# x kept on chip up to the feed-forward part, the bias added behind the second norm, scans and row squares at other places of the cross rounds

### Which function is being tuned?

```python
x = x + xattn(layernorm(x), ctx)     # 16 heads of 64; q = xn @ Wq.T; k, v = split(ctx @ Wkv.T); causal softmax; @ Wout.T
x = x + attn(layernorm(x))           # qkv = xn @ w_qkv + b_qkv; one key and one value head for 16 query heads; causal; @ w_fc + b_fc
x = x + ffn(layernorm(x))            # h = relu(xn @ ternary(W_fc).T)**2; rms_norm(h) @ ternary(W_proj).T
```

### What does the change do?

x gets a place of its own (xs), so that the second load, the store behind the first addition and the third load go away; the store behind the second addition stays. The bias is loaded earlier and added in four parts behind the second norm, ahead of all scaling of ternary weights. Block 2 of w_qkv is loaded ahead of the copy of k to the upper partitions (kdup). In the cross rounds, the scans move to the start of ScalarE's round, the squares of context and value weights in round 1 move behind the weights' high parts and behind the values, and the sums for the scales are made within rounds 2 and 7. ScalarE runs a one-element Exp behind the second norm. The sum of the probabilities and their division are parted, with the low part of the output between them. The scratch tiles move with x. The core of the diff, with engine names in place of line numbers:

```diff
@@ addresses @@
+        spent = at("spent", CX + 16736, [P, 1], F32)
...
-        junk = at("junk", XT + 36864, [P, KD, P], F32)
+        junk = at("junk", SCR + 16384, [P, KD, P], F32)
...
-        xs = at("xs", SCR, [P, TT, D], F32)
-        xd = at("xd", XT, [P, TT, D], F32)
+        xs = at("xs", XT + 32768, [P, TT, D], F32)
...
-        bias_wide = at("bias_wide", CX, [P, D], F32)
+        bias_wide = at("bias_wide", WB + 16384, [P, D], F32)
@@ GpSimd @@
             def add_bias(j):
 
-                pool.wait_ge(x_pair[j], 32)
-                part = xd[:, :, cols(j, WIDE)]
+                part = xs[:, :, cols(j, WIDE)]
...
-            for b in range(2, NB):
-                if b > 2:
-                    scale_ternary(b - 3, (b + 1) % 2)
-            scale_ternary(NB - 3, 1)
-            scale_ternary(NB - 2, 0)
+            pool.wait_ge(xn_ready, 2 * TT)
             pool.wait_ge(bias_wide_in, 16)
-            add_bias(0)
-            add_bias(1)
-            scale_ternary(NB - 1, 1)
-            add_bias(2)
-            scale_ternary(NB, 0)
-            scale_ternary(NB + 1, 1)
-            add_bias(3)
-            for c in range(NB + 2, READY - 1):
+            for j in range(4):
+                add_bias(j)
+            for c in range(READY - 1):
                 scale_ternary(c, c % 2)
             pool.wait_ge(ow_split, NB)
-            normalise(2, xd)
+            normalise(2, xs)
@@ TensorE, cross_round @@
                 scores(0, t - 1)
                 q(2)
+                if t in (2, NB - 1):
+                    bound_sums(2 if t == 2 else 3, 1 if t == 2 else 2)
...
             cross_round(1, 1, False)
-            bound_sums(2, 1)
             for t in range(2, NB):
                 cross_round(t, t % 2, True)
-                if t == NB - 2:
-                    bound_sums(3, 2)
@@ SyncE (the DMA issues) @@
-            for t in range(4):
-                load_wout(t)
-
-            sp.wait_ge(o_hi, 2 * NB)
-            back(xs, x_rows, 0)
-            load_wout(4)
-            for j in range(1, 4):
-                back(xs, x_rows, j)
-            for t in range(5, NB):
+            for t in range(NB):
                 load_wout(t)
...
             load_w(wnat[:, :, :], cols_of(wqkv, 0), wnat_in)
-            sp.wait_ge(x_added, 1)
-            sp.dma_start(spill, xs[:, :, :]).then_inc(x_spilled, 16)
             sp.wait_ge(w_split, 2)
             load_w(wnat[:, :, :], cols_of(wqkv, 1), wnat_in)
-
-            sp.wait_ge(k_ready, NB + 1)
-            sp.dma_start(kT[HD:P, :], kT[0:HD, :]).then_inc(kdup_in, 16)
             sp.dma_start(bias_wide[:, :], bfc.partition_broadcast(P)).then_inc(bias_wide_in, 16)
...
-            sp.wait_ge(x_spilled, 16)
+            load_w_block(2)
+            sp.wait_ge(k_ready, NB + 1)
+            sp.dma_start(kT[HD:P, :], kT[0:HD, :]).then_inc(kdup_in, 16)
             load_out_block(0)
             for c in range(2):
                 load_wf(c)
             for t in range(2, NB):
-                load_w_block(t)
+                if t > 2:
+                    load_w_block(t)
                 load_wf(t)
...
-            sp.wait_ge(q_ready, 2 * NB)
-            sp.wait_ge(x_spilled, 16)
-            for j in range(4):
-                back(xd, spill, j)
-                if j == 0:
-                    load_out_block(4)
+            load_out_block(4)
...
             sp.wait_ge(x_added, 2)
-            sp.dma_start(spill, xd[:, :, :]).then_inc(x_spilled, 16)
+            sp.dma_start(spill, xs[:, :, :]).then_inc(x_spilled, 16)
@@ ScalarE, cross_round @@
                 kv_weight_high()
+                if t in (2, NB - 1):
+                    banks.skip(1)
+                for i in scans_in(t):
+                    scan_square(i)
                 if attend:
                     take_probs()
...
-                else:
-                    row_squares(ctxnat, 0)
-                    act.wait_ge(wv_in, 16)
-                    row_squares(wvnat, NB)
                 if t < NB - 1:
                     weight_rows_up(t + 1)
                     weight_high(1 - u, 0)
...
+                if not attend:
+                    row_squares(ctxnat, 0)
+                    act.wait_ge(wv_in, 16)
                 take_projection(u, qT, q_ready, q_scale[:, t, 1:2])
-                for i in scans_in(t):
-                    scan_square(i)
                 take_projection(1 - u, kT, k_ready)
                 take_values(0)
                 take_projection(u, vT, v_ready)
-                if t in (1, NB - 2):
-                    banks.skip(1)
+                if not attend:
+                    row_squares(wvnat, NB)
...
             norm_by_quarters(1)
+            nc.scalar.activation(spent[:, :], ones[:, :], ACT.Exp)
             natural_high(1, 2 * NB + 1)
...
             act.wait_ge(proj_done, proj.now())
-            act.wait_ge(x_spilled, 16)
@@ VectorE, cross_round @@
                 kv_weight_low()
+                if t == 2:
+                    value_bound()
+                elif t == NB - 1:
+                    weight_bounds()
                 mask_scores(0, t - 1)
+                if t in (2, NB - 1):
+                    take_sums(2 if t == 2 else 3)
                 if attend:
                     take_probs()
                 shift_scores(0, t - 1)
+                if t == 2:
+                    value_scales()
+                elif t == NB - 1:
+                    weight_scales()
...
             cross_round(1, 1, False)
-            value_bound()
             for t in range(2, NB):
                 cross_round(t, t % 2, True)
-                if t == NB - 2:
-                    weight_bounds()
@@ VectorE, output_projection @@
-                    if p == 0:
-                        dve.wait_ge(x_pair[pair], 16)
-                    else:
+                    if p == 1:
                         dve.wait_ge(bias_added, pair + 1)
...
                 shift_scores(p, NB - 1)
+                sum_probs(p, NB - 1)
                 out_low(p, NB - 2)
                 if p == 0:
                     banks.skip(2)
-                scale_probs(p, NB - 1)
+                divide_probs(p, NB - 1)
@@ VectorE, self_round @@
-                scale_probs(1, t - 1)
+                sum_probs(1, t - 1)
                 if attend:
                     out_low(1, t - 2)
+                divide_probs(1, t - 1)
```

More of the change, by code:

```diff
@@ L170, in perceiver_layer @@
         SUMS = 3 * NB + 1
[L171 to L176, removed]
-        junk = at("junk", XT + 36864, [P, KD, P], F32)
+        scanned = at("scanned", CX + 16384, [P, SUMS], F32)
+        rowsq = at("rowsq", CX + 16512, [P, NB], F32)
+        rowfield = at("rowfield", CX + 16544, [P, 2], I32)
+        q_scale = at("q_scale", CX + 16576, [P, NB, 2], F32)
+        qkv_scale = at("qkv_scale", CX + 16640, [P, 2], F32)
+        rowexpo = at("rowexpo", CX + 16672, [P, 1], I32)
+        junk = at("junk", SCR + 16384, [P, KD, P], F32)
         largest = at("largest", CONST + 3840, [P, 4], F32)
@@ L237, in perceiver_layer @@
         wnat_in, kvnat_in, swnat_in = sem("wnat_in"), sem("kvnat_in"), sem("swnat_in")
-        x_pair = [sem(f"x_pair{j}") for j in range(4)]
         x_spilled = sem("x_spilled")
@@ L943, in load_wout @@
                 load_w(flat, rows_of(wout, t), wnat_in)
-            def back(dst, src, j):
-                sp.dma_start(dst[:, :, cols(j, WIDE)], src[:, :, cols(j, WIDE)]).then_inc(x_pair[j], 16)
-            for t in range(4):
-                load_wout(t)
-            sp.wait_ge(o_hi, 2 * NB)
-            back(xs, x_rows, 0)
-            load_wout(4)
-            for j in range(1, 4):
-                back(xs, x_rows, j)
-            for t in range(5, NB):
+            for t in range(NB):
                 load_wout(t)
@@ L1078, in _ @@
             sp.wait_ge(h_relu, HB)
-            sp.wait_ge(x_spilled, 32)
+            sp.wait_ge(x_spilled, 16)
             reload(0)
@@ L1413, in square @@
                 nc.scalar.activation(sq[:, :], hq[c % 2][:, :], ACT.Square, scale=up2[:, par(c)]).then_inc(sq_ready, 1)
-            act.wait_ge(x_spilled, 32)
+            act.wait_ge(x_spilled, 16)
             for c in range(HB):
@@ L1509, in value_bound, with value_scales @@
                 told(bounds_ready, 1)
-                take_sums(2)
+            def value_scales():
                 exponents(2, 24)
@@ L1523, in weight_bounds, with weight_scales @@
                 told(bounds_ready, 2)
-                take_sums(3)
+            def weight_scales():
                 exponents(3, 24)
@@ L1625, in scale_probs, with sum_probs, divide_probs @@
             def scale_probs(p, t):
+                sum_probs(p, t)
+                divide_probs(p, t)
+            def sum_probs(p, t):
                 dve.wait_ge(probs_ready, t + (NB * p + 1))
                 link(nc.vector.reduce_sum(rowsum[:, :], probs[:, :, :], AX_X))
+            def divide_probs(p, t):
```

(20 more changed lines are left out.)

### What does the profiler show before the change?

The page is one execution under the profiler, slowest core; times in us unless marked ns, Lnnn a source line. Parts: engine busy times, 40 slices in busy tenths (PEclk is TensorE's granted clock), DMA queues, the critical chain, the costliest instruction groups (busy, mean ns, idle before and its releaser), DMA issues.

```text
span 1030.3 us, 20788 instructions
## 1 busy us (share of the span) xinstructions
PE 990.6 (96%) x8826; PEld 703.9 (68%) x8826; DVE 687.4 (67%) x1141; ACT 523.2 (51%) x911; POOL 263.5 (26%) x136
## 2 busy tenths in 40 slices
PE   7879999999999999989999999999999999999998
PEld 6546666688996545568887444444446999999997
DVE  7534554554465499886997999999987665565601
ACT  3566566541123445542224877877799434444410
POOL 2100000000011011124323566566566222222200
PEclk9989999999999999999999999999999999999999
DMA  8423432016114532326415333332443645636431
GB/s 276 140 92 132 152 121 94 22 62 205 42 42 184 154 93 83 119 77 215 123 53 227 121 123 114 111 133 93 133 133 124 214 154 168 195 131 207 153 110 45
DMA packets 76156, 133.21 MB, mean 129 GB/s; under 512 B 5984, under 2 KB 44896, under 8 KB 75808
## 3 DMA queue, kind: packets, MB, share of 16 engines
q1 hardware_dynamic: 76064, 131.88, 38.9%
HBM read 102.24 MB, written 29.36 MB: 128 GB/s over the span
## 4 chain that ended last, share of the span: by engine, by line
PE 79%; DVE 8%; ACT 7%; issue 3%; DMA 2%; SPq 1%; POOL 0%; DVEq 0%; POOLq 0%
PE pj L865 22%; PE pj L814 21%; PE pj L451 15%; PE pj L641 10%; PE tr L418 6%; ACT scan L1182 3%; PE sc L528 2%; PE sc L505 2%; DMA ctxnat<-in_ctx 1%; DVE wb L1710 1%; DVE gsum L1707 1%; DMA wnat<-in_L_attn_w_qkv 1%; DVE xd L1761 1%; PE sc L438 1%; ACT qT L1119 1%
## 5 line engine op out<-in xcount | busy, mean ns | idle before, releaser
L865 PE MATMUL pj<-ternP,hsplit 128*128 128x256 bf16 x2048 | 228.1, 273 | 0.0
L374 POOL TENSOR_TENSOR wb<-wb,gscale 128x1024 bf16<-128x1024 bf16 x64 | 124.1, 1938 | 374.8 <-DVE wb L1712 374.8
L865 PEld LDWEIGHTS pj<-ternP,hsplit 128*128 128x128 f16 x2048 | 199.2, 98 | 22.6
L641 PE MATMUL pj<-owt,ot_hi 128*128 128x256 f16 x1024 | 172.0, 275 | 3.5 <-DVE xd L1761 3.3
L814 PE MATMUL pj<-xf_hi,ternP 128*128 128x512 f16 x512 | 154.9, 379 | 0.0
L814 PE MATMUL pj<-xf_lo,ternP 128*128 128x512 f16 x512 | 154.9, 379 | 0.0
L451 PE MATMUL pj<-xt_hi,wboth 128*128 128x512 f16 x512 | 148.6, 384 | 3.8 <-ACT kT L1119 2.3
L641 PE MATMUL pj<-owt,ot_lo 128*128 128x256 f16 x512 | 140.6, 275 | 0.0
L1293 ACT ACTIVATE turned<-tr,up 128x128 bf16<-128x128 bf16 x256 | 69.3, 382 | 98.1 <-PE tr L418 98.1
L641 PEld LDWEIGHTS pj<-owt,ot_hi 128*128 128x128 f16 x1024 | 99.9, 99 | 16.4 <-DVE xd L1761 3.2
L1707 DVE TENSOR_REDUCE gsum<-wb 128x16 f32<-128x1024 bf16 x64 | 77.6, 1212 | 47.1 <-ACT wb L1278 46.9
(11 more groups left out here) (170 smaller groups left out, 1383.3 us busy)
## 6 DMA issues: line engine op xcount, KB each, us to landing
wf<-in_L_ffn_W_fc SPq DMA_DIRECT2D x32, 512.0 KB, 4.0
ternary_kept<-turned SPq DMA_DIRECT2D x64, 256.0 KB, 2.0
ternP<-ternary_kept SPq DMA_DIRECT2D x64, 256.0 KB, 2.9
wf<-in_L_ffn_W_proj SPq DMA_DIRECT2D x32, 512.0 KB, 4.8
scan<-in_L_attn_w_qkv SPq DMA_DIRECT2D x9, 512.0 KB, 4.6
xs<-in_x SPq DMA_DIRECT2D x8, 512.0 KB, 10.1
wnat<-in_L_xattn_Wq SPq DMA_DIRECT2D x8, 512.0 KB, 6.4
scan<-in_L_xattn_Wout SPq DMA_DIRECT2D x8, 512.0 KB, 5.5
```

The source lines that it names most:

```text
L374: nc.gpsimd.tensor_tensor(part, part, gscale[u][:, :].unsqueeze(2).to_broadcast([P, GR, GROUP]), ALU.mult).then_inc(tern_ready, 1)
L641: last = nc.tensor.matmul(part, ot[op][:, k, i * P:(i + 1) * P], owt[pair][:, :, wp, k, :], start=(k == 0 and op == wp and i % 2 == 0), st ...
L865: last = nc.tensor.matmul(pj[s][n][:, (i % 2) * WIDE:(i % 2 + 1) * WIDE], hsplit[:, blk, part, i * P:(i + 1) * P], ternP[c // 2 % 2][:, :, ...
```

### What were the times without the change?

| | before |
|---|---|
| median of 3 runs | 1032.6 us |
| profiled execution | 1032.42 us |
| its span | 1030.3 us |
| TensorE (PE) busy | 990.6 us, 96% |
| VectorE (DVE) busy | 687.4 us, 67% |
| ScalarE (ACT) busy | 523.2 us, 51% |
| GpSimd (POOL) busy | 263.5 us, 26% |
| moved by DMA | 133.21 MB |

### What happened to the run time?

Change in run time: -2.2%.

The changed kernel took 1010.26 us, the median of 4 runs (1009.08 to 1010.91), against 1032.37 us before. The ratio is 0.9781, with a 95% interval from 0.9764 to 0.9798, so the change made the kernel 22.1 us faster. The profiled execution took 1010.09 us with a span of 1008.1 us.

What follows compares the result with a forecast made beforehand. TensorE, busy 96% of the span, was taken to bound the kernel. Removed waits of 3 + 2.3 + 2 + 2.3 + 3 = 12.6 us, less 0.6, gave 12 us off 1032.6: 1020.6 us, range 1014 to 1027.

Steps and rivals of the forecast that it cites:

- The cross rounds: Cross attention rounds: TensorE's waits shrink by 3 of 5.8 us (weight rows), 2.3 us (k) and 2 us (sums).
- The start of self attention: Start of self attention: without the spill of x, the weight load starts about 10 us earlier; the 2.3 us score-read wait goes.
- The bias adds: Second output projection: four GpSimd adds of 4.5 us leave; 3 of TensorE's 3.3 us wait for xd goes.
- The copy of k: Self attention: the later kdup transfer, now behind a weight load, may give 0.6 us back.
- The way to the other side: Behind the second norm: adds hold VectorE's low parts, 18 us lost against 12 won, about 1039 us; chance of slower 0.04.

### Why was the prediction right in direction and too small?

The main cause of the 22.1 us: ScalarE and VectorE no longer hold up TensorE in three places, and TensorE's clock falls less behind those waits. In the two traces TensorE's idle time fell by 15.4 us (39.7 to 24.3), and its busy time by 6.8 us with the same matmuls. On the chip the order of the cross rounds accounts for 9.5 us by the ratios to the kernel before and 10.3 us by the medians (with it put back alone the kernel took 1020.52 us in place of 1010.26), the place of the bias adds for 8.4 us (1018.61 us, about 1 us of it a hold that the kernel before did not have), and the table load and the bias load, both made earlier, for 3 to 4 us (1013.46 us against 1010.41 us, both with the store of x in place). The transfers of x that went are no part of it as far as can be seen: the store put back alone cost nothing (1010.41 us); the stretch with the second load took no less time without it than before (129.58 us before, 130.56 us after, 1.0 us of it a wait for the copy of k); and with the bias adds back but no third load the part from the last scores to the end took 585.7 us against 583.9 us before. No run puts these two loads back alone.

- **A wait was priced at its own length.** I added up the waits of TensorE that would go, 12.6 us, and took that for the gain. This is the step that failed. The trace before shows about 17 us at half the clock, in four places at TensorE's waits, TensorE working for 14.9 of them; the one after shows 3.4 us. That gave 5.7 us more, 0.6 in the rounds, 1.7 at the start of self attention and 3.4 in the second output projection, and it is more than half of the 10.1 us that I missed. The rest is idle time: 15.4 us of it went in place of my 12, 0.8 more in the rounds, 1.1 more at the start of self attention, 1.2 more from round 3 on, 0.7 at the start of the trace, which is luck, less 0.4 for the copy. The last 1.1 us is busy time at full clock, 0.4 of it at that start. The mean granted clock of 0.992 and one slice at 8 tenths stood on the page. With the old order of the rounds and its wait of 5.8 us filled by transposes the clock stayed full, and the next scores came 1.6 us sooner.
- **The cross rounds.** I expected 7.3 us of waits (3 of the 5.8 in front of the weight rows, 2.3 for k, 2 for the sums). It was 8.1 us: 3.6, 2.3 and 2.2. Round 1 left 2.3 us waiting for the q projection, as I had thought, and round 2, with the squares of the value weights ahead of it and the sums within it, took 0.9 us longer than before. The mechanism was right.
- **The start of self attention.** I said that the 4 MB store of x made block 2 of the weights late, and put 2.3 us on it. The sign was right and the reason wrong. With the store put back alone the kernel took 1010.41 us, the same as without it; the store had landed 8 us before block 2 could be loaded at all. I also had the load start about 10 us earlier; counted from the scores of round 1 it started 8.7 us ahead in place of 2.7, so 6 us earlier. What counted was the exponentials' start: the bias load ahead of block 2 in the queue and the table load of 1.28 us put it off from 7.5 to 10.8 us behind the scores (10.8 us before, 5.5 us in the changed kernel), and with these two put back the stretch took 31.54 us, as before (31.59 us). A second wait, 1.1 us for q, hung on the same delay, and I had not counted it. The load of block 2 was on the chain, as I had read, but the chain does not say which of the things ahead of a load made it late.
- **The bias adds.** I read a small VectorE operation of 4.4 us beside a GpSimd add of 4.5 us as a hold, which was right, and then counted only the one TensorE wait of 3.3 us that it fed. VectorE has almost no slack in that stretch: it was busy, holds included, for 57.09 of the 60 us from 480 to 540. The holds of the adds came to about 8.1 us in the trace before (0.9 for the last division, 4.3 for the row powers, 2.9 for an output weight). The wait of 2.6 us for the rows of the third norm, behind the same projection, I did not count; it was 0.5 us after the change and 1.7 us with the adds put back. The wait of 1.0 us for the held division went as well, but in its place came waits of 1.6 us for a read of scores and 0.9 us for a transposed weight block. From the last scores to the end 6.7 us were won, 3.2 of them idle time and 3.4 of them clock; putting the adds back cost 8.4 us.
- **The parted sum and division** I left out. The last scores waited 1.1 us (for q) in place of 2.1 us (for the low part of the output), in every kernel with the new order: 1.0 us. No run puts the old order back, so that it is the parting is read from the traces and not shown.
- **The copy of k.** I gave 0.6 us back for it; it was 1.0 us. A GpSimd add had held the low part of block 1 for 4.89 us in place of 1.28, block 2 was issued late, and the copy stood behind it. It takes both: the wait was absent when the store and the old order of transfers were put back (low part 3.12 us), and also when block 2 stayed ahead of the copy but the adds were moved back to the second output projection (low part 1.28 us).
- **The way to the other side,** that the adds would hold the low parts behind the second norm, did not come about: each took 0.69 or 0.68 us, as before, with adds running beside them. They read PSUM.

The start of the two traces differs by 1.1 us for the first transfers, which is no work of the change.

What stays open: how the gain at half clock splits over the stages in every execution. That it is there is on record: the mean granted clock was 0.998 in all four executions of the changed kernel and 0.987 to 0.993 in the 21 of the kernel before that ran beside the experiments, which is about 4 us at half speed against 14 to 27. But where the falls stand varies: the profiled executions of the experiments had from 0 to 10 us of them between start and end, so a stage's share is good to a microsecond or two and no better, and the parts put back one by one need not add up to 22.1 us exactly.

### What carries over to other kernels?

Price a TensorE wait with the clock rows beside it: what the waits take away is idle time plus half of the work done at half clock behind them, and here waits of 2 to 3 us were followed by it in some executions and not in others. Before moving a GpSimd instruction, look at which VectorE instructions run beside it in the old and in the new place, and put it where those read PSUM or reduce. When a late transfer is on the chain, list everything ahead of it (queue order, semaphore, the landing of the store) with its own time; only the last one to end is worth anything, and work put on the consumer's engine, like a table load, counts the same.

### What did the runs show of the hardware?

VectorE instructions that read two operands from SBUF, or a TENSOR_SCALAR of 4 columns in SBUF, stood still beside a GpSimd TENSOR_TENSOR until it ended: the TENSOR_SCALAR took 4.43 us in place of 0.17 and ended with it, the others took 5.48 and 4.22 in place of 1.28 and ended 1.1 us behind it. In the changed kernel the four adds behind the norm, an instruction beside them that kept its length, and the one that they held are:

```profile
310.48 18.92 POOL L364 TENSOR_TENSOR xs<-xs,bias_wide 128x2048 f32<-128x2048 f32 x4
```

```profile
317.71 0.68 DVE L1432 TENSOR_TENSOR xt_lo<-sc,xt_hi 128x512 f16<-128x512 f32 x1
320.14 4.89 DVE L1734 SCALAR_TENSOR_TENSOR wboth<-wnat,qkv_scale,wboth 128x1024 f16<-128x1024 f32 x1 [1.75 <-ACT wboth L1235]
```

The reverse holds too: four adds of 4.5 us would be 18.1 us and took 18.92, since the last one, next in line while the held instruction ran, took 5.50. A subtraction out of PSUM, a reduction (1.22 us) and the statistics of the norm kept their lengths beside an add. The Trainium skill (GPSIMD Engine Reference, section "8. Key points") names contention over the shared SBUF interfaces with VectorE instructions in a 2-port perf mode or with two SBUF inputs; by that rule, the trace agrees for the instructions with two SBUF inputs, while no view here shows in which mode the TENSOR_SCALAR ran. That such an instruction waits for one GpSimd instruction to end, and not for a share of the port, is what the adds cut in two halves of 2.3 us show (3.31 and 2.05 us in place of 5.48 and 4.22).
